# A sparse-attention decoder layer: the row check summed later, turned rows copied later, and the exact search as a loop

**Profiler page.** One profiled execution on the slowest core, in us unless ns is written; L12 is line 12 of the kernel. 1 busy time (PEld: TensorE's weight loads), 2 busy tenths in 40 slices (PEclk: granted clock), 3 DMA queues, 4 the chain that ended last, 5 costly groups with the idle time before them and its releaser, 6 DMA issues.

```text
span 2022.5 us, 36161 instructions
## 1 busy us (share of the span) xinstructions
PE 1558.4 (77%) x9826; PEld 1057.7 (52%) x9826; DVE 1472.2 (73%) x3704; ACT 1508.3 (75%) x3759; POOL 309.0 (15%) x1060
## 2 busy tenths in 40 slices
PE   4556565666888888878888888798768888888991
PEld 2334343444555555645555555465445656656891
DVE  3888988888898888869889988788875323453525
ACT  5787888787899988879889988888865343554671
POOL 0111111111111111111111111111110000031106
PEclk8677777787899989979989999899878988999996
DMA  3000000000000000000010000000000015211334
GB/s 107 10 14 12 10 20 15 12 9 22 22 18 28 20 17 17 25 25 17 18 38 20 20 17 25 25 18 15 20 9 12 22 38 202 89 52 46 102 100 128
DMA packets 58276, 72.44 MB, mean 36 GB/s; under 512 B 6288, under 2 KB 51088, under 8 KB 57744
## 3 DMA queue, kind: packets, MB, share of 16 engines
q1 hardware_dynamic: 54928, 61.11, 9.6%
q0 software_dynamic: 3072, 8.39, 1.3%
HBM read 50.47 MB, written 19.01 MB: 34 GB/s over the span
## 4 chain that ended last, share of the span: by engine, by line
PE 33%; issue 28%; DVE 22%; ACT 11%; POOL 3%; DVEq 2%; DMA 1%; SPq 0%; POOLq 0%; ACTq 0%
PE sc L585 5%; PE bank_a L576 5%; PE bank_b L763 5%; PE pt L591 4%; DVE next L1096 3%; DVE ps_sb L1134 3%; PE ox_ps L599 3%; DVE below L1085 3%; DVE neg_max L1143 3%; PE os_ps L599 3%; ACT side_unused L872 2%; PE sc L840 2%; ACT s_sb L864 2%; ACT side L876 2%; POOL y_pick L548 2%
## 5 line engine op out<-in xcount | busy, mean ns | idle before, releaser
L872 ACT ACTIVATE side_unused<-s_sb,neg_cut 128x512 bf16<-128x512 f32 x512 | 366.0, 736 | 0.0
L1134 DVE SCALAR_TENSOR_TENSOR ps_sb<-s_sb,found,ps_sb 128x512 f32<-128x512 f32 x256 | 181.5, 745 | 117.5 <-issue 91.4
L1143 DVE TENSOR_REDUCE neg_max<-sc 128x1 f32<-128x512 f32 x256 | 163.9, 682 | 138.2 <-PE sc L585 137.9
L895 ACT ACTIVATE px_sb<-sc,neg_max 128x512 f32<-128x512 f32 x256 | 174.5, 692 | 103.4 <-DVE neg_max L1143 102.8
L591 PE MATMUL pt<-ident,ps_sb 128*128 128x128 f32 x1024 | 156.7, 298 | 120.8 <-DVE ps_sb L1134 64.6
L864 ACT ACTIVATE s_sb<-sc 128x512 f32<-128x512 f32 x256 | 151.6, 605 | 120.7 <-PE sc L585 120.3
L591 PEld LDWEIGHTS pt<-ident,ps_sb 128*128 128x128 f32 x1024 | 120.3, 150 | 174.6 <-issue 91.2
L876 ACT ACTIVATE side<-s_sb,neg_cut 128x512 bf16<-128x512 f32 x256 | 184.6, 734 | 18.6 <-POOL neg_cut L454 18.5
L907 ACT COPY px_T<-pt 128x512 f32<-128x512 f32 x256 | 140.4, 604 | 62.6 <-PE pt L591 60.4
L591 PE MATMUL pt<-ident,px_sb 128*128 128x128 f32 x1024 | 153.8, 294 | 28.5 <-ACT px_sb L895 23.1
L885 ACT ACTIVATE ps_sb<-s_sb,neg_top 128x512 f32<-128x512 f32 x256 | 172.8, 736 | 0.0
(11 more groups left out here) (224 smaller groups left out, 3239.3 us busy)
## 6 DMA issues: line engine op xcount, KB each, us to landing
ws_pair<-w_self SPq DMA_DIRECT2D x96, 128.0 KB, 2.0
wx_pair<-w_cross SPq DMA_DIRECT2D x96, 128.0 KB, 2.0
x_pages<-blank SPq DMA_DIRECT2D x3, 1664.0 KB, 14.3
x_page<-x_pages SPq DMA_DIRECT2D x39, 128.0 KB, 2.1
y_rows<-y_page SPq DMA_DIRECT2D x39, 128.0 KB, 1.7
w_gu<-w_gate_up SPq DMA_DIRECT2D x8, 512.0 KB, 5.0
x_T<-xT SPq DMA_DIRECT2D x4, 512.0 KB, 3.9
x_res<-x SPq DMA_DIRECT2D x4, 512.0 KB, 4.0
```

The costliest lines, as they stand in the source:

```text
L872: ins = nc.scalar.activation(side_unused[:, i, :], s_sb[:, j, i, :], ACT.Sign, bias=neg_cut[:, j, c, i:i + 1], scale=1.0, accum_out=sides[ ...
L895: nc.scalar.activation(px_sb[:, k, :], sc[h][:], ACT.Exp, bias=neg_max[:, k:k + 1], scale=1.0, accum_out=sumx[:, pair % 2, at:at + 1]).the ...
L1134: nc.vector.scalar_tensor_tensor(out=ps_sb[:, i, :], in0=s_sb[:, g % RING, i, :], scalar=found[:, g % RING, 1, i:i + 1], in1=ps_sb[:, i, : ...
L1143: nc.vector.tensor_reduce(neg_max[:, k:k + 1], sc[h][:], AX.X, ALU.max, negate=True).then_inc(max_ready, 1)
```

**Starting point.**

| | before |
|---|---|
| time, median of 3 runs | 2024.08 us (2017.26 to 2024.52) |
| profiled execution, its time / its span | 2024.24 / 2022.5 us |
| granted TensorE clock, mean | 0.882 |
| busy PE / DVE / ACT / POOL | 1558.4 / 1472.2 / 1508.3 / 309.0 us |
| chain that ended last | PE 33%, issue 28%, DVE 22%, ACT 11%, POOL 3% |
| the four turnings of x1 (L784): PE idle before them | 22.7 us in 8 waits |
| VectorE's reads of the sums (L1114, L1115) | 64 of each, the second 140 ns |

**Computes.**

```python
dots = einsum('bhid,bhjd->bhij', q, k) * scale          # 4 x 16 x 512 x 512
thresh = top_k(dots, 51)[0][..., -1:]
dots = where(dots >= thresh, dots, -max)
out = softmax(dots) @ relu(v)
x = layernorm(x + out @ W_out + b_out)
x = layernorm(x + cross_attention(x, ctx) @ w_o + b_o)
x = layernorm(x + moe(x, top 2 of 8))
```

**Patch.** TensorE sums `row_ok` behind the first half of the self scores, not ahead of it. VectorE reads only the least of the four sums, one instruction in place of two. The turning of x1's rows stands behind ScalarE's and TensorE's other parts of the step (the projection of keys, cross scores, turned self rows), on both engines. The exact search copies the tile first and then runs its rounds as a loop of six turns on fixed tiles and one round behind it; where the least sum is under 128, all four tiles of the group are searched, without a branch for each.

```diff
--- before.py
+++ after.py
@@ -148,7 +148,7 @@
                 ones_col = ss("ones_col", [P, 1])
                 row_ok = ss("row_ok", [P, GT])
                 rows_ok = ss("rows_ok", [1, 8], I32)
-                best = ss("best", [P, ROUNDS, 8])
+                best = ss("best", [P, 8])
                 ps_sb = ss("ps_sb", [P, GT, T])
                 ps_T = ss("ps_T", [P, 2, NT, 2 * P])
                 sums, invs = ss("sums", [P, 2, TP]), ss("invs", [P, 2, TP])
@@ -691,12 +691,12 @@
             for p in range(-1, LAST + GROUPS):
                 c = p - SHIFT
                 old, weigh = self_group(p, 3), self_group(p, 4)
+                self_scores(p, 0)
                 if old is not None:
 
                     pe.wait_ge(ok_ready, old + 1)
                     after(pe, os_ready, (old - 1) // 2)
                     nc.tensor.matmul(ok_ps, ones_col[:], row_ok[:], start=True, stop=True).then_inc(ok_summed, 1)
-                self_scores(p, 0)
                 turn_cross(p, 2 * c - 1)
                 if p == SORT + 4:
                     count_places(0, 0, EARLY)
@@ -704,7 +704,7 @@
                     for h in range(2):
                         pe.wait_ge(turned_s[h], 2 * (weigh + 1))
                     pe.wait_ge(vs_copied, weigh // 2 + 1)
-                    after(pe, ok_read, 2 * upto(p - 2, NG))
+                    after(pe, ok_read, upto(p - 2, NG))
                     if weigh % 2 == 0:
                         after(pe, os_ready, weigh // 2)
                     weigh_values(os_ps, vs_sb[:, weigh // 2 % 3], ps_T, weigh % 2).then_inc(pvs_done, 1)
@@ -772,18 +772,6 @@
                         pe.wait_ge(turned_s[h], 2 * NG)
                         after(pe, turned_x[h], upto(2 * c + 1, 2 * NG))
                     turn_rows(b, pt)
-                b = turning(p)
-                if b is not None:
-
-                    pe.wait_ge(x1_ready, NT * (b + 1))
-                    for h in range(2):
-                        after(pe, turned_s[h], upto(2 * (p - 3) + 1, 2 * NG))
-                        after(pe, turned_x[h], upto(2 * c + 1, 2 * NG))
-                    for q in range(DC):
-                        for i in range(NT):
-                            last = nc.tensor.transpose(pt[q][:, i * P:(i + 1) * P], x1[:, i, q * P:(q + 1) * P], ident[:])
-                    last.then_inc(nt_ready, 1)
-                    pe.wait_ge(nt_copied, DC * (b + 1))
                 if m is not None:
 
                     after(pe, added, outs_before(p + 1))
@@ -805,6 +793,18 @@
                     pe.wait_ge(qks_ready, 2 * m + 1)
                     pe.wait_ge(ws_loaded[2], 16 * (m + 1))
                     project_v(ws_pair, x_T[:, 0], x_T[:, 1], P).then_inc(vs_proj, 1)
+                b = turning(p)
+                if b is not None:
+
+                    pe.wait_ge(x1_ready, NT * (b + 1))
+                    for h in range(2):
+                        after(pe, turned_s[h], upto(2 * (p - 3) + 2, 2 * NG))
+                        after(pe, turned_x[h], upto(2 * c + 1, 2 * NG))
+                    for q in range(DC):
+                        for i in range(NT):
+                            last = nc.tensor.transpose(pt[q][:, i * P:(i + 1) * P], x1[:, i, q * P:(q + 1) * P], ident[:])
+                    last.then_inc(nt_ready, 1)
+                    pe.wait_ge(nt_copied, DC * (b + 1))
                 if k is not None:
 
                     pe.wait_ge(vx_copied, k + 1)
@@ -984,13 +984,6 @@
                 b = p - SORT + 1
                 if 0 <= b < B - 1:
                     copy_x2(b, pt)
-                b = turning(p)
-                if b is not None:
-
-                    act.wait_ge(nt_ready, b + 1)
-                    after(act, qx_proj, PAIRS * b)
-                    for q in range(DC):
-                        nc.scalar.copy(x1_T[:, q, :], pt[q][:]).then_inc(nt_copied, 1)
                 if m is not None:
 
                     act.wait_ge(ks_proj, m + 1)
@@ -1009,6 +1002,13 @@
                 if old is not None:
                     copy_turned_self(old, 2)
                     copy_turned_self(old, 3)
+                b = turning(p)
+                if b is not None:
+
+                    act.wait_ge(nt_ready, b + 1)
+                    after(act, qx_proj, PAIRS * b)
+                    for q in range(DC):
+                        nc.scalar.copy(x1_T[:, q, :], pt[q][:]).then_inc(nt_copied, 1)
                 if k is not None:
 
                     act.wait_ge(qx_proj, k + 1)
@@ -1060,15 +1060,17 @@
             def exact_search(j, i):
 
 
-                scores = s_sb[:, j, i, :]
-                for q in range(ROUNDS):
+                dve.drain()
+                nc.vector.tensor_copy(exact[:], s_sb[:, j, i, :])
+                dve.drain()
+                with dve.Fori(0, ROUNDS - 1):
+                    nc.vector.max(best[:], exact[:])
                     dve.drain()
-                    nc.vector.max(best[:, q, :], scores)
+                    nc.vector.match_replace(exact[:], best[:], exact[:], TAKEN)
                     dve.drain()
-                    if q < ROUNDS - 1:
-                        nc.vector.match_replace(exact[:], best[:, q, :], scores, TAKEN)
-                        scores = exact[:]
-                nc.vector.tensor_copy(found[:, j, 1, i:i + 1], best[:, ROUNDS - 1, KTH:KTH + 1])
+                nc.vector.max(best[:], exact[:])
+                dve.drain()
+                nc.vector.tensor_copy(found[:, j, 1, i:i + 1], best[:, KTH:KTH + 1])
                 dve.drain()
 
             def top(g, i):
@@ -1111,19 +1113,16 @@
             def read_ok(g):
 
                 dve.wait_ge(ok_summed, g + 1)
-                nc.vector.tensor_copy(rows_ok[0:1, 0:GT], ok_ps).then_inc(ok_read, 1)
-                nc.vector.tensor_reduce(rows_ok[0:1, GT:GT + 1], ok_ps, AX.X, ALU.min).then_inc(ok_read, 1)
+                nc.vector.tensor_reduce(rows_ok[0:1, 0:1], ok_ps, AX.X, ALU.min).then_inc(ok_read, 1)
 
             def check(g):
 
                 dve.wait_ge(found_ready, g + 1)
-                alone(dve, ok_read, 2 * g + 2)
-                least = dve.value_load(rows_ok[0:1, GT:GT + 1], min_val=0, max_val=P)
+                alone(dve, ok_read, g + 1)
+                least = dve.value_load(rows_ok[0:1, 0:1], min_val=0, max_val=P)
                 with dve.If(least < P):
                     for i in range(GT):
-                        rows = dve.value_load(rows_ok[0:1, i:i + 1], min_val=0, max_val=P)
-                        with dve.If(rows < P):
-                            exact_search(g % RING, i)
+                        exact_search(g % RING, i)
 
             def mask(g, i):
```

**Effect.** Slower: a run takes 0.52% more time than it did.

The changed kernel takes 2032.36 us (median of 5 runs, 2031.9 to 2034.58) against 2024.08 us before: ratio 1.0052, with a 95% interval of 1.0036 to 1.0069 (ratios here are of mean times, so they can differ a little from the quotient of the medians). It is slower, by 8 us. The profiled execution has a span of 2032.8 us, 10.3 us more than before; the mean granted TensorE clock is 0.889 against 0.882.

What follows compares the result with a forecast made beforehand. With TensorE, VectorE and ScalarE each busy about three quarters of the span, who waits for whom was taken to count. 2024 - 28 (order, copy, turnings) + 44 (search) = 2040 us, range 2005 to 2066 us, 8 times in 10.

Steps and rivals of the forecast that it cites:

- order of sum and rows: TensorE's wait for row_ok: scores put first fill at most 31 us of it; part returns, so 20 us off.
- skips over the search, and the missing copy of the sums: VectorE behind the check: 8 us off for the missing copy and four later turnings of rows; nothing for the skips.
- search of four tiles: VectorE's one searched group, without slack: four tiles searched instead of one, with loop turns, 44 us or more on.
- this risk: On steps where the scores wait for VectorE, TensorE's sum now comes later; no size of its own.
- Nothing off VectorE's 91.4 us behind the check: VectorE's own 91.4 us behind the check stay, because the register load and the outer branch stay.
- The prediction's rival: VectorE's issue gap shrinks from 2 to 1 us in 46 cases: 46 us off, near 1994 us; no separate chance given.
- 34 us for three more tiles: VectorE's search: one tile takes 11.1 us with a copy of about 0.6 us, four take 44.4 us.
- 24 turns of the loop: Loop overhead in VectorE's search: 0.4 to 0.8 us a turn, 10 to 19 us on for 24 turns.

**Why the prediction was right about the direction and wrong about most of its terms.**

The main cause: where a group needs the exact search, the changed kernel searches four tiles and not one. From VectorE's read of the least sum to the mask behind the search that takes 51.65 us in place of 15.1 us, and TensorE waits 45.9 us for it in one piece. With a branch for each tile put back, and with it the read of the four sums, but the loop kept, the kernel took 2010.6 us, ratio 0.9937 to the kernel before, against 1.0052 for the change. The late sum on TensorE adds to it: with the sum alone put back the kernel took 2022.8 us, ratio 1.0004. Against both stands a gain of about 35 us, most of it from a shorter skip: in the groups that need no search VectorE branches over it, and with the search as a loop it gets past it sooner.

Predicted were 2040 us (2005 to 2066 us); the measured 2032.4 us come about like this. The milestone is VectorE's read of the least sum, once in each of 64 groups; its start is compared with that of the kernel before, at the 63rd group, just ahead of the search, and at the 64th, just behind it (us, profiled executions, spans 2022.5 before and 2032.8 after):

| step | predicted | measured | from |
|---|---|---|---|
| order of sum and rows | -20 | +16 at the 63rd group | a run with these two moves alone, +16.3; the whole change less a run with the new read and search alone, 15.9 |
| skips over the search, and the missing copy of the sums | -8, for the copy and the four later turnings; nothing for the skips | -35 at the 63rd group | the run with the new read and search alone, -35.1 |
| search of four tiles | +44 or more | +36.5 | the same run and the whole change, 63rd to 64th group |
| behind the 64th group | nothing | -7 | the whole change, from 17.3 to 10.3 |

**20 us off for putting scores ahead of TensorE's sum.** This step failed, sign and all. The prediction counted TensorE's waits for `row_ok` (103.0 us in 33) as time into which scores fit. They did fit: these waits fell to 69.1 us. But TensorE's wait wasn't the one that ended last. In the steps in which TensorE itself comes late, VectorE is what waits, and it waits for the sum: 16.2 us became 34.4 us, and with the sum alone put back it was 16.2 us again. The prediction named this risk in a sentence ("the sum now comes later") and gave it no number, though the six matmuls' 0.94 us stood in its own row; in a stretch where the granted clock was 0.50 (1.2 GHz) they took 1.6 us. An instruction of 0.1 us that another engine waits for belongs ahead of one of 1.6 us that nobody waits for yet. The late turning of the rows has a share in the 16 us that depends on the sum's place: undone alone it gave back 9.0 us at the 63rd group with the sum late and 1.1 us with the sum early, and in run times nothing clear of noise.

**Nothing off VectorE's 91.4 us behind the check, because the register load and the outer branch stay.** This failed too. They do stay, and a skip over the search still takes 1.17 us on average where the short ones took 1.33 us. What went were the 12 skips of 3.5 to 3.8 us, one of them at the last group. With the new read and search alone, 27.5 of the 35 us arise in the eleven groups with a long skip ahead of the search. The other 7.6 us have two sources that weren't told apart: the short skips, 8.4 us shorter in all, and the copy of the four sums. The prediction had the copy at 6 to 7 us (64 times about 0.1 us); the two read instructions overlap, and the copy's removal took about 4 us off them in all 64 groups. A glance at the single times behind the mean of 2 us would have shown two kinds, one at 1.3 us and one at 3.6 us, and that the longest value, 3.7, was no outlier. The prediction's rival, that a shorter, branch-free body shortens the skips (46 us, to 1994 us), was nearly the right mechanism, given as the less likely one. It is the shorter body alone: with the branches inside it put back and the loop kept, there was still no skip over 2 us.

That it is the length of the code that matters was shown by writing the loop out: same order, same branches, same data, and 13 skips over 2 us where there had been none; the kernel took 2059.1 us, ratio 1.0175. The number of packets of the second instruction queue goes with it: 193 with the long search, 146 with the loop, 189 with the loop written out. And in each of the 12 long skips of the kernel before, and each of the 13 of the loop written out, a packet of this queue ends 1.3 to 1.5 us ahead of VectorE's next instruction. The Trainium skill, "Runtime: NRT & Kernel Launch", section "Instruction fetch mechanics", has a mechanism: instructions come in blocks of 16 KiB, and "a taken branch whose target isn't in the current 2-page window forces a DMA fetch of the target page before execution can continue". The trace agrees in that a packet comes in during each long skip and VectorE goes on behind it, and in that the long skips move to other groups when the code changes length; the packets of this queue are of 8 KiB. Which block a branch lands in no run here shows.

**The search: 34 us for three more tiles, and 10 to 19 us for 24 turns of the loop.** Right in kind and on the path, as argued from TensorE's 10.40 us wait beside the one search of before; too high in size. A tile takes 12.7 us in the loop (1479.52 to 1492.25, the start of the next tile's copy at that time). Of that the copy is 0.43 us, not 0.6, and six turns at 0.26 us are 1.6 us; the estimate of 0.4 to 0.8 us a turn, taken from idle times around other branches, was too high, and 24 turns are 6.2 us. What it left out is that the branches around the search became cheaper: 1.57 us ahead of it and 3.00 us behind it before, 0.88 us and 0.15 us now. Four tiles are 50.6 us (1479.52 to 1530.13), 40.1 us more than the one of before, less 3.5 us at the branches: 36.6 us, not 44.

**The tail.** The prediction had no term for it. 7 us of the loss are given back behind the last self group, where only cross-attention is left. It goes with TensorE's granted clock: over the same 2718 matmuls behind the 64th group TensorE is busy 409.5 us at 0.91 before and 402.4 us at 0.93 after, 7.1 us less. The other kernels with the rows turned late give back 2.7 to 5.7 us there and are busy 3.3 to 5.9 us less; the two that turn early with the new search give back 0.3 and 0.5 us and are busy 0.1 and 0.2 us less. How the later turning brings a higher clock there was not followed.

So the sum of the terms, 16 - 35 + 36.5 - 7 = +10.5, is the 10.3 us of span. That the forecast came so close was luck: the order was off by 36 us and the skips by 27 us, in opposite directions, and the search and the tail by 7 to 8 us each. What held was that the search of four tiles is the largest loss and lies on the path.

**What to carry to other kernels.**

A wait that looks long on one engine isn't a place to put work unless that engine is the one that ends last; ask who waits for what stands behind it, and let short instructions that release another engine go first. Where a rare case is handled in a branch, its length is paid by some of the common cases that skip it (12 of 63 here, 2.3 us each), so a loop of a few instructions is worth its overhead (0.26 us a turn here, 24 turns, once); but shortening the code is no reason to do the rare work four times: the kernel with the inner branches was 10 us later at the 63rd group and saved 35 us in the search. And a mean of 2 us may be two kinds of events: look at the single times before saying that a change can't touch them.

**What the runs showed of the hardware.**

- VectorE's skip over a branch has two durations. From the end of the read to the next instruction it takes 1.3 to 1.6 us in most groups and 3.5 to 3.8 us in a dozen when the skipped code is the written-out search; with the looped search 0.95 to 1.4 us, with the exception of one at 1.85 us where the mask waits for ScalarE too, and never over 2 us.
- The long ones (groups 4 to 6, 14 to 16, 29 to 33, and the last, before; mostly others, single or in twos and threes, when the code has another length) go with the packets of the second instruction queue: in each, a packet of 8 KiB ends 1.3 to 1.5 us ahead of the next instruction.
- A loop turn on VectorE with constant addresses costs 0.26 us over the same instructions written out: 0.34 us idle before most first instructions of a turn, against about 0.07 us between the two instructions in straight code.
- In the changed kernel TensorE's granted clock behind the 64th group was 0.93 in place of 0.91, and the same 2718 matmuls kept it busy 402.4 us in place of 409.5 us.
